# Values, maxima and the first expert in another order: a hand-written schedule of two attention and two feed-forward layers

### What is the reference?

```python
x = x + _L0_xattn_ref(_layernorm(x, axis=-1), ctx_1024, ctx_1024, mask_BxS2_bf1, ...)   # 16 heads of 8
x = x + _L0_ffn_ref(_layernorm(x, axis=-1), ...)      # router, top 2 of 8 experts, 128 -> 512 -> 128, relu
x = x + _L1_xattn_ref(_layernorm(x, axis=-1), ctx_1024, ...)   # 16 heads of 64, rotary keys, scores clipped
x = x + _L1_ffn_ref(_layernorm(x, axis=-1), ...)      # quantised rows and weights, 128 -> 128
```

```python
scores = jnp.einsum('bqhd,bkhd->bhqk', q, k) * scale
scores = jnp.where(mask, scores, jnp.asarray(NEG_INF, scores.dtype))
attn = jax.nn.softmax(scores, axis=-1)
out = jnp.einsum('bhqk,bkhd->bqhd', attn, v)
...
logits = flat_x @ W_router + b_router
top_vals, top_idx = jax.lax.top_k(logits, TOP_K)
router_weights = jax.nn.softmax(sparse_logits, axis=-1)
...
h = jax.nn.relu(flat_x @ W1[e] + b1[e])
y = h @ W2[e] + b2[e]
final_output = final_output + y * w[:, None]
```

### What was edited?

EARLY goes from 7 to 5 and FRONT from 13 to 12: five values stand ahead of the list, seven between the pairs of maxima ahead of unit 0 (two of them side by side, since the pair ahead of the tenth is left out and follows behind it), and four instead of three in the units, one each in units 0 to 3. Within a unit one maximum now stands ahead of the value (and of "pz") and one behind it. Unit 0 waits for ten values to be copied and unit 1 for twelve, where unit 0 waited for all thirteen. The tail of batch 0 moves from units 20, 21, 22, 24, 27 and 29 to 20, 23, 26, 27, 29 and 31. The first expert's first half ("hid", 0) moves ahead of the last group of sums, and waits for the exponential of unit 30 for its banks 0 and 1 and for that of unit 31 for its banks 2 and 3.

```diff
--- before.py
+++ after.py
@@ -48,8 +48,8 @@
 GROUPS = B * G
 UNITS = B * H
 QG = UNITS // 4
-EARLY = 7
-FRONT = 13
+EARLY = 5
+FRONT = 12
 MAGIC = 1.5 * 2.0 ** 23
 
 
@@ -237,19 +237,20 @@
                 order.extend([("mr", QG - 1, half) for half in range(2) if ("mr", QG - 1, half) not in order][:1])
 
         for n in range(EARLY, FRONT):
-            next_maxima(2)
+            next_maxima(0 if n == EARLY + 4 else 2)
             order.append(("v1", n))
         tail = [[("t1", b * QT), ("t1", b * QT + 1), ("t2", b), ("wo", b), ("yt", b), ("rt", b), ("wt", b), ("b2", b)]
                 for b in range(B)]
 
-        tail_at = dict(zip((20, 21, 22, 24, 27, 29), tail[0]))
+        tail_at = dict(zip((20, 23, 26, 27, 29, 31), tail[0]))
         for u in range(UNITS):
             order.append(("st", u))
+            next_maxima(1)
             if u < 2 * CT - FRONT:
                 order.append(("v1", FRONT + u))
+                next_maxima(1)
             if u == 4:
                 order.append(("pz",))
-            next_maxima(2 if u < 4 else 1)
             if u > 4 and u % 4:
                 order.append(("pv", u // 4 - 1, u % 4 - 1))
             next_maxima(1)
@@ -257,8 +258,9 @@
                 order.append(("pv", u // 4 - 1, 3))
             if u in tail_at:
                 order.append(tail_at[u])
+        order.append(("hid", 0))
         order += [("pv", 2 * G - 1, k) for k in range(KT)]
-        order += [("hid", 0), ("wt", 0)]
+        order.append(("wt", 0))
         left = list(tail[1])
         kp_at = {1: 0, 2: 1, 4: 2, 6: 3, 8: 4, 9: 5, 10: 6, 11: 7}
         for n in range(B * E):
@@ -1008,8 +1010,8 @@
                     b, h = u // H, u % H
                     if u % 2 == 0:
                         pe.wait_ge(misc_done, misc[("mr", u // 4, u % 4 // 2)])
-                    if u == 0:
-                        pe.wait_ge(v1_sb, FRONT)
+                    if u < 2:
+                        pe.wait_ge(v1_sb, FRONT - 2 + 2 * u)
                     if u >= 2:
                         pe.wait_ge(st_exp, u - 1)
                     for k in range(KT):
@@ -1075,11 +1077,12 @@
                     n = item[1]
                     b, e = n // E, n % E
                     if n == 0:
-                        pe.wait_ge(st_exp, UNITS)
                         pe.wait_ge(in_w1, 16)
                     if n % E == 0:
                         pe.wait_ge(misc_done, misc[("yt", b)])
                     for f in range(FT):
+                        if n == 0 and f % 2 == 0:
+                            pe.wait_ge(st_exp, UNITS - 1 + f // 2)
                         if n == B * E - 2:
                             pe.wait_ge(q1_sb, 2)
                             pe.wait_ge(misc_done, misc_out)
```

### What did one profiled run look like?

The page is one execution under the profiler, slowest core; times in us unless marked ns, Lnnn a source line. Parts: engine busy times, 40 slices in busy tenths (PEclk is TensorE's granted clock), DMA queues, the critical chain, the costliest instruction groups (busy, mean ns, idle before and its releaser), DMA issues.

```text
span 273.3 us, 5268 instructions
## 1 busy us (share of the span) xinstructions
PE 246.3 (90%) x2062; PEld 159.0 (58%) x2062; DVE 176.5 (65%) x386; ACT 129.4 (47%) x198; POOL 49.6 (18%) x86
## 2 busy tenths in 40 slices
PE   0699988999996989999999998999999999999952
PEld 0374334334443548798897777886666668666541
DVE  6731948777773432557566962077996975799565
ACT  5466466677765855324343234545436341444100
POOL 7409001011111100332234633001200000110011
PEclk9999999999999999999999999999999999999995
DMA  6434468776500000006024064600000000000001
GB/s 209 171 100 129 133 171 155 194 254 271 148 10 2 0 2 0 2 0 155 0 46 111 0 140 92 155 2 0 4 2 0 2 2 0 2 2 0 4 0 40
DMA packets 8097, 18.53 MB, mean 68 GB/s; under 512 B 1264, under 2 KB 3640, under 8 KB 7672
## 3 DMA queue, kind: packets, MB, share of 16 engines
q1 hardware_dynamic: 7413, 12.90, 18.0%
q10 hardware_dynamic: 659, 5.29, 5.4%
HBM read 12.45 MB, written 1.45 MB: 51 GB/s over the span
## 4 chain that ended last, share of the span: by engine, by line
PE 74%; DVE 14%; issue 4%; ACT 4%; DMA 2%; POOL 1%; POOLq 0%; DVEq 0%; SPq 0%; ACTq 0%
PE b L920 45%; PE st L920 26%; DVE nmax L715 5%; DVE reg_p L858 3%; DVE rs L870 2%; DMA ctx_tok<-in_ctx 2%; ACT reg_p L627 1%; POOL rstd L435 1%; PE b L1037 1%; ACT reg_p L581 1%; PE b L924 1%; ACT reg_q L585 1%; DVE y L656 1%; DVE st L680 1%; DVE w L865 0%
## 5 line engine op out<-in xcount | busy, mean ns | idle before, releaser
L715 DVE TENSOR_REDUCE nmax<-b 128x1 f32<-128x512 f32 x64 | 41.8, 686 | 19.9 <-PE b L920 19.7
L920 PE MATMUL b<-reg_p,v 128*32 128x256 f32 (+1 forms) x768 | 50.7, 382 | 1.3 <-ACT reg_z L592 1.1
L627 ACT ACTIVATE reg_p<-st 128x1024 f32<-128x1024 f32 x32 | 31.1, 1023 | 43.4 <-PE st L920 43.4
L604 ACT ACTIVATE reg_z<-st,small 128x256 f32<-128x256 f32 x56 | 24.5, 474 | 32.8 <-PE st L920 32.8
L581 ACT ACTIVATE reg_p<-st 128x1024 f32<-128x1024 f32 x32 | 32.2, 1023 | 9.6 <-PE st L920 8.1
L920 PEld LDWEIGHTS b<-w,reg_z 128*128 128x128 f32 x256 | 30.9, 192 | 4.9 <-issue 4.5
L920 PEld LDWEIGHTS b<-reg_p,v 128*32 128x32 f32 (+1 forms) x768 | 19.8, 102 | 22.5 <-issue 10.6
L920 PE MATMUL st<-v,reg_k 64*128 64x256 f32 x256 | 32.0, 389 | 0.3 <-ACT reg_p L627 0.2
L920 PE MATMUL b<-w,reg_z 128*128 128x128 f32 x256 | 31.5, 276 | 0.0
L858 DVE TENSOR_SCALAR reg_p<-reg_p 128x1024 f32<-128x1024 f32 x32 | 22.5, 702 | 10.9 <-ACT reg_p L627 10.8
L920 PEld LDWEIGHTS st<-v,reg_k 64*128 64x128 f32 x256 | 23.7, 186 | 7.9 <-issue 3.8
(11 more groups left out here) (178 smaller groups left out, 295.0 us busy)
## 6 DMA issues: line engine op xcount, KB each, us to landing
w<-in_w ACTq DMA_DIRECT2D x2, 2048.0 KB, 8.8
reg_k<-reg_p SPq DMA_DIRECT2D x16, 128.0 KB, 2.4
reg_k<-reg_q SPq DMA_DIRECT2D x16, 128.0 KB, 2.4
reg_k<-k_scr SPq DMA_DIRECT2D x12, 96.0 KB
reg_k<-k_scr SPq DMA_DIRECT2D x3, 384.0 KB
k_scr<-reg_z SPq DMA_DIRECT2D x6, 128.0 KB
reg_q<-q_scr SPq DMA_DIRECT2D x12, 48.0 KB
reg_q<-q_scr SPq DMA_DIRECT2D x3, 192.0 KB
```

What stands on the lines that cost most here:

```text
L604: nc.scalar.activation(hT[:, n % 2, f, :], hidden(n, f), ACT.Relu, bias=b1[:, n % E, f:f + 1]).then_inc(h_sb, 1)
L627: nc.scalar.activation(prob[:, u % RING1, :], st2[u % 2][:, :], ACT.Exp, scale=DK1 ** -0.5).then_inc(st_exp, 1)
L715: nc.vector.tensor_reduce(nmax[:, q, i:i + 1], bank[4 + mx % 2], AX.X, ALU.max, negate=True).then_inc(mx_done, 1)
L920: return nc.tensor.matmul(o, l, r, start=start, stop=stop)
```

### How long did it take before?

| what | value |
|---|---|
| median of 3 runs | 274.98 us (274.18 to 275.97) |
| the profiled execution | 275.01 us, of which the span of the trace is 273.3 us |
| TensorE busy | 246.3 us (90%), 2062 matmuls |
| VectorE / ScalarE / GpSimd busy | 176.5 (65%) / 129.4 (47%) / 49.6 us (18%) |
| DMA | 18.53 MB, mean 68 GB/s |

### What happened to the run time?

Change in run time: -1.1%.

| | before | after |
|---|---|---|
| median of 12 runs each | 275.87 us | 275.32 us |
| lowest | 274.18 | 270.75 |
| profiled execution | 275.01 | 274.55 |
| its span | 273.3 | 272.8 |
| its mean granted clock of TensorE | 0.990 | 0.973 |

The ratio of after to before is 0.989 [0.984, 0.993], which is 275.0 x 0.989 = 271.9 us against the 273.4 predicted. It leaves out runs over 1.5% above the fastest of their kernel: three of before's twelve, at 293 to 301 us, and seven of the changed kernel's, five of which took only 275.2 to 279.9 us. So the ratio tells of the better runs of the changed kernel, and the two medians differ by 0.2% alone. The other nine runs of before lie between 274.2 and 277.4 us, ten of the changed kernel's between 270.8 and 279.9. This wider spread is what the experiments had to explain.

What follows compares the result with a forecast made beforehand. TensorE was taken as the bound, busy throughout from 103 us, with batch 1's rows holding the front until 54.6 us. The sum was 275.0 - 0 (front) - 1.6 (end of batch 0) = 273.4 us, range 271.4 to 276.9.

Steps and rivals of the forecast that it cites:

- The bound: Expert stage, 103 to 165 us: TensorE busy 61.92 of 62.00 us, so anything earlier at 103 arrives earlier at the end.
- The landing is a time on the clock, not a place in TensorE's order: Batch 1's first maxima: rows land at about 54.6 us whatever TensorE does, so the front is worth 0 us.
- the front passes after all: Rival at batch 1's first maxima: rows land earlier and the front's 3 us arrive, 270.4 us; chance 0.06.
- the lower of my two sums: Front up to batch 1's first maxima: 0.86 + 0.78 + 1.1 - 0.86 = 1.9 us earlier at least.
- the 3.6 us end of my range: Front up to batch 1's first maxima: at most some 3.6 us, adding the 1.72 us that VectorE starts earlier.
- The rival: TensorE's clock falls in the new wait at batch 1's first maxima, costing 2.5 us: 275.9 us; chance 0.15.
- The end: Last units of batch 0: waits of 4.12 us go, 2.64 are left, worth 1.5 up to 1.9; taken as 1.6.
- the 0.3 left of the third row product's wait: End of batch 0: only unit 25 between the two last row products, so 0.3 us of a 0.68 wait comes back.
- the 0.5 of GpSimd's split: End of batch 0: the 0.95 us wait for the last maxima's split falls to 0.5 behind the second transposes.
- the 1.84 ahead of the transposes of y: End of batch 0: new wait of 1.84 us, from 3.80 us of VectorE and GpSimd work less 0.44 and 1.52.
- the 1.13 of the last sums: Sums of the last four units: their 1.13 us wait goes, since the first expert stands ahead of them.
- The load of w1: Among batch 1's rows: load gives way, 0 us; its rival had rows 4.9 us later, 278.3 us, chance 0.10.

Runs made afterwards that it cites:

- the wait for y filled: Changed kernel plus two useless matmuls in the wait ahead of the transposes of y only; median 271.67 us, ratio 0.986.
- the first expert alone: Kernel before with only the first expert's first half moved ahead of the last group of sums; median 274.68 us, ratio 0.997.
- the front alone: Changed kernel with the end of batch 0 put back as before; median 276.22 us, ratio 0.995.
- both waits filled: Changed kernel plus two useless matmuls in each of its two waits, for the first rows and for y; median 271.88 us, ratio 0.985.
- transposes later: Changed kernel with the transposes of y behind unit 30 instead of unit 29; median 270.86 us, ratio 0.981.
- front wait filled: Changed kernel plus two useless matmuls in the wait for the first quarter's rows only; median 273.30 us, ratio 0.989.
- w1 later: Changed kernel with EARLY 6 instead of 5 and the w1 load issued in unit 9 instead of unit 6; median 276.30 us, ratio 0.995.
- six values: Changed kernel with six values instead of five ahead of the first maximum, two maxima ahead of each of the next six; median 272.55 us, ratio 0.990.
- six values and the transposes later: Changed kernel with six values ahead of the first maximum and the transposes of y behind unit 30; median 270.11 us, ratio 0.979.
- the end's units alone: Kernel before with only the new units for the tail of batch 0; median 276.81 us, ratio 0.990.
- the end alone: Kernel before with the change's end of batch 0 and first expert, front as before; median 274.51 us, ratio 0.993.

### Why was the prediction right, and where it was not?

The time came out within the range and on the border of "within 1%", but by luck: two errors offset each other. The front, which I took at nothing, passed in part, and falls of the clock, which I left out of the sum, took about as much back. The spans can be put together from two stretches, with the kernel whose wait for y is filled as the change without falls. From before to that kernel, batch 1's first maxima start 54.61 - 52.46 = 2.15 us earlier and the end takes 25.77 - 23.76 = 2.01 less; the sum of 4.16 is the difference of the spans, 273.3 - 269.1 = 4.2.

Not all of the 2.15 us is the change's. Work that the change doesn't touch stands ahead of the first value, and in the profiled executions it ends at different times. The kernel before, and the one with the first expert alone, which has the same front:

```profile
12.45 2.07 PE L920 MATMUL b<-yT,l0w 128*128 128x512 f32 x2 [1.86 <-ACT yT L550]
...
19.89 6.17 PE L920 MATMUL st<-reg_p,ctxT 128*128 128x512 f32 x14
```

```profile
12.45 1.12 PE L921 MATMUL b<-yT,l0w 128*128 128x512 f32 x2 [1.61 <-ACT yT L551]
...
17.22 6.17 PE L921 MATMUL st<-reg_p,ctxT 128*128 128x512 f32 x14
...
24.07 0.59 PE L921 MATMUL b<-reg_k,reg_q 78*128 78x512 bf16 x2 [0.67 <-DMA reg_k<-k_scr]
...
53.75 0.61 PE L921 MATMUL b<-reg_k,reg_q 78*128 78x512 bf16 x2 [0.81 <-DMA reg_q<-q_scr]
```

The same two passes take 2.07 us in one and 1.12 in the other, the values start 2.67 us apart, and in the second the front of before waits for the first rows and for batch 1's rows as the changed one does. With the wait for y filled the values start at 19.21, 0.68 us ahead of before's 19.89. Without these 0.68 the front is worth some 1.5 us in these two executions and the whole change some 3.5.

From that kernel to the profiled execution of after, the front loses 54.22 - 52.46 = 1.76 us, the end 25.38 - 23.76 = 1.62 and the rest 0.33: 3.71, and the spans differ by 3.7. Of the 1.76, 0.33 is the first rows' later landing (24.96 for 24.63). So the two falls of the clock take some 3.0 us of the change's gain back.

**The bound** held: from 103 us on TensorE was as busy as before, and what was won ahead of it arrived at the end.

**The step that failed: "The landing is a time on the clock, not a place in TensorE's order", at about 54.6 us.** The wait that I forecast exists; its time is not fixed. ScalarE's first copy waits for the same rows, and where its wait ends with the transfer it shows the landing: 54.6 us in the kernel before, but 52.3 with the front alone, 52.9 three times (both waits filled, transposes later, front wait filled), 53.4, 53.8 and 53.8 (w1 later, the first expert alone, six values). In these last seven the rows held TensorE, for 0.18 to 1.12 us by the brackets. With the wait for y filled, and with six values and the transposes later, TensorE was there at 52.46 and 52.51 and found them. In the kernel before, the two met by coincidence: with the end's units alone changed, the maxima start at 54.61 again, and nothing waits for the rows. I had one execution, in which ScalarE's copy waited for that transfer at the moment when TensorE started, and took a coincidence of two clocks for a bound. Whether the change itself brings the landing forward isn't shown: with the front of before it is seen at 53.75 and 54.6, with the changed one, where it is seen, at 52.3 to 53.8.

So the rival "the front passes after all", if the rows land earlier, to which I gave 0.06, was nearest the truth in mechanism, at some 1.5 us for my 3, nearer the lower of my two sums, 1.9 us. My sign for it, a start before 54 us, didn't show it in the profiled execution: there the fall in front puts the start at 54.22.

**A term that was missing: the wait for the first quarter's rows.** I asked what rows stand at the far end of the front, and not what rows stand at its beginning. The first maximum was to start 1.72 us earlier; it started 0.94 earlier, behind a wait of 1.95 us, and even that only because the values began at 18.55 us in that execution, 1.34 before those of before. In three other executions with five values in front and nothing put into the wait it was 0.96, 1.06 and 1.49 us. Where the first maximum waits, the rows come at 23.8 to 25.3 us, whichever front it is. From the first maximum to batch 1's first maxima it takes 54.61 - 25.90 = 28.71 us in the kernel before and 52.46 - 24.63 = 27.83 with the wait for y filled: 0.88 us is what the new order of the front itself gives there. That is why VectorE's earlier start, the 3.6 us end of my range, didn't come.

**The clock.** The rival was right that a new wait would lower it and wrong on place and price. It had one fall at batch 1's maxima, for 2.5 us. In the profiled execution there were two, behind the first rows' wait and behind the wait for y, for 1.42 and 1.62 us: the half clock lasted some 3.4 us in the rows above, and not the 4.2 and more that I took from the kernel's start. The second wait I had forecast to 0.03 us, and even so I tied the rival to the first alone. The Trainium skill ("TensorE: Matmul & The Clock Gate", Part 1) says that an array left idle goes back to half clock; the traces agree where it is seen, and add that half clock followed the same 1.81 us in four of six executions: in that of after, with the front filled, with w1 later and with the end's units alone; not with six values nor with the end alone. They also show it behind shorter waits, 0.95 and 0.68 us with the front alone.

**The end** was right term by term: 0.19 for the 0.3 left of the third row product's wait, 0.46 for the 0.5 of GpSimd's split, 1.81 for the 1.84 ahead of the transposes of y, 1.10 for the 1.13 of the last sums. The sum was 1.95 to 2.01 without a fall, for 1.6. The brackets give 4.12 - 0.19 - 0.46 - 1.81 = 1.66 of it; where the other 0.3 come from isn't shown, and I had allowed up to 1.9 for what the brackets leave out.

**The load of w1** costs nothing, as I took it. The Trainium skill ("DMA: Bandwidth & Descriptors", "Queues, rings and completion order") has each engine take turns between its queues; by that the rows should have come earlier without the load beside them, and 53.41 against 53.83 doesn't show it, since the landing varies by more from one execution to the next.

What stays open: what moves the landing of batch 1's rows by two us from one execution to the next, why a wait brings a fall in one execution and not in another, what brings the falls of the kernel before, and what the runs of 280 to 300 us are, which most of these kernels have, that of before too.

### What carries over to other kernels?

A start time that two engines share in one profile is not yet a bound; look for a wait in front of the engine that you mean to speed up, and if there is none, it may go ahead. A landing read from one profile is one draw: here it moved by two us, and the start of the values by more, so a gain read from two profiles has to be taken from a common point in both. Moving work away from the front of a queue moves the next item against its own inputs: ask for the landing of the first thing that now comes earlier as well as the last. And a wait of TensorE is priced with what the clock may do behind it: taking a wait from 1.81 to 0.45 us with work that was there anyway gave 1.0 us, and in the profiled executions no fall, worth 1.6 more, came behind it.

### What was unexpected in the hardware?

Matmuls of no use made the kernel faster: two in each of the two waits brought the median from 275.32 us to 271.88, and its six runs lie within 1.02 us of each other. And half clock came also where nothing had been changed (48 to 58 us with the end alone, 87 to 90 with the front alone), so an experiment on one part of such a kernel can be hidden by a fall in another: the granted clock has to be read in each profile before two of them are compared.

The mean granted clock doesn't tell everything either. Where the same two passes at 12.45 us took 2.07 us in one execution and 1.12 in the other, the granted clock reads 1.00 in both (the kernel before, then the first expert alone):

```profile
12.00:14.00 2.00, 1.55 (x2) 0.84 (x3) 1.88 (x4) 1.17 (x3) 0.00 (x0) 1.00 0.07 20
```

```profile
12.00:14.00 2.00, 1.55 (x8) 1.08 (x9) 1.88 (x4) 1.55 (x5) 0.00 (x0) 1.00 0.09 31
```

So the start of such a kernel is compared by the length of the same instructions.
